# Two graph layers on one core: eight of twelve exponents on ScalarE, division spread over units, row sums between products, last cell in halves

## The chip, the core and the metric

The kernel runs on one core of a Trainium2 chip. A core has TensorE (PE; it multiplies matrices out of SBUF into the eight banks of PSUM, and PEld is its weight load), VectorE (DVE), ScalarE (ACT), GpSimd (POOL) and SyncE (SP, which here only issues transfers). Each engine takes its own instructions in order, and engines wait for each other on semaphores. The metric is the device time of one execution in microseconds (us); less is better.

## What is computed

A residual block with two attention layers over a graph of N = 4096 nodes with 128 features. The adjacency matrix `adj` is 4096 x 4096, about 1% full, of zeros and ones.

```python
h = relu(layernorm(x));  x = x + L0(h, adj)
h = relu(layernorm(x));  x = x + L1(h, adj, adj)

# L0: s = leaky(a_src[None, :] + a_dst[:, None]) * mask;  e = exp(s - max) * mask
#     elu(e / sum(e) @ (h @ W.T))
# L1: adjacency without its diagonal; dn = its diagonal
node_support = A @ h
edge_output  = gru(node_support, h, edge weights)
for each of 3 heads:
    hW = h @ gat_W[k];  hp = A @ hW
    e  = leaky(hp @ gat_a[k][:128])          # one score a node
    att = softmax over the neighbours j of row i of e[j];  head = att @ hW
edge_support = mean of the heads
node_output  = gru(edge_support, h, node weights)
return dn * edge_output + dn * node_output
```

All inputs and the output are float32.

## The kernel before

P = 128, T = 32 row tiles of 128 nodes, Q = 4, NG = 8 groups of four tiles, C = 8 chunks of 512 columns. The program is written by hand as two blocks, `front` (lines 112 to 710) and `back` (from line 712), each with a program for every engine. All engines meet at the border between the blocks; nothing of the second starts before everything of the first has ended. The transposed adjacency lies in SBUF as `mask` in eight bits. Order and waits are explicit.

**Front.** Norm and transposes of x and the first products (lines 615 to 652), then the first layer's weights and products (`rel` on ACT line 354, `w` on DVE line 555, float32 products on PE line 663), then A @ h (line 670), the scores `e` (line 678), transposes (line 709), and at the end a short chain on DVE and ACT from `e_all` (line 592) to the weights `pw` (line 383), the factors `g_all` and the exponent parts `kb`.

**Back, first part: row sums and mixing.** `exponents(r, j)` (lines 1102 to 1108) is a group of four products of 32 columns that lie beside each other in PE's array; 32 values of j give in one bank the power of two that every one of 2048 target nodes needs for its softmax sum. There are two rounds r. `mixed(j)` (line 1121) multiplies a tile of h with all three head matrices (float32, 384 columns) into one of four banks; DVE (line 968) or ACT (line 907) scales the result into `full`, ACT rounds it to 16 bits (line 913), DVE keeps the rest (line 973, `low`). Round 0 goes ahead of and between the first ten `mixed`; `row_factors(0)` (lines 976 to 981) turns its bank into row factors, which SP writes out and reads back as `nrow` (`keep_rows`, `rows`, lines 801 to 811).

**Back, second part: 64 units.** Unit n is chunk c = n // 8 of target nodes and row group r = n % 8 of four source tiles. For each of three heads k DVE multiplies mask and row factor (line 1005, 2048 elements a partition) into `uw[:, k]`, and then each of four tiles gets its exponent: a sum with `kb` and a maximum with zero in 16-bit integers. ACT does the first JA[k] = 2 of the four (line 921), DVE the other two (line 1012). PE then does 96 products a unit (line 1156) of 128 x 129. `uw` exists once a head: DVE's multiplication for the next unit waits for PE's products of the same head (`mm_done`). POOL's queue loads the mask of each unit into `m16`, two units deep. After chunk c, `drain` (lines 1015 to 1036) divides the heads' sums by their totals and adds the heads: one reciprocal and twelve small instructions, two tiles of four after the first unit of the next chunk, two after the second. Round 1 of `exponents` stands on PE ahead of units 1 to 4, eight groups each, and `row_factors(1)` on DVE after unit 5.

**Back, third part: the cells.** For q = 0 to 7: the gate products on PE, sigmoid and tanh on ACT, and on DVE `candidate` (lines 1054 to 1064), `blend` (1066 to 1072), the sum of the two cells `y_t` (1097), after PE's transposes `finish` (1074 to 1085), and a transfer out.

Of the kernel before, what the change touches and what calls it, by code (L numbers as in the profile page):

```python
# [24 lines left out]
ALU = mybir.AluOpType  # L25
# [17 lines left out]
def graph_layers(nc, x, adj_t, w0, w0_t, att_src, att_dst, gat_w, gat_w_t, gat_a,  # L43
                 e_wih_t, e_whh_t, e_bih, e_bhh, n_wih_t, n_whh_t, n_bih, n_bhh, out):
    P = 128
# [29 lines left out]
    with main:  # L75
# [16 lines left out]
        pw = sb("pw", [P, T, H], BF16)  # L92
# [19 lines left out]
        with ExitStack() as front:  # L112
# [19 lines left out]
            banks = ps("banks", [P, 8, 512], front)  # L132
# [129 lines left out]
            def _(pool):  # L262
                pool.memset(ident[:, :], 0.0).then_inc(id_ready, 1)
                pool.memset(off[:, :], 1.0).then_inc(off_ready, 1)
                pool.memset(b76[:, :], 76.0).then_inc(b76_ready, 1)
                pool.wait_ge(id_ready, 1)
# [18 lines left out]
            def _(act):  # L285
# [97 lines left out]
                act.activation(pw[:, :, :].rearrange("p t h -> p h t"), d_all[:, :, :], ACT.Exp,  # L383
# [230 lines left out]
            def _(pe):  # L614
# [31 lines left out]
                last.then_inc(wa_done, 1)  # L646
                pe.wait_ge(exp_out, 1)
# [4 lines left out]
                pe.transpose(bank[0][0:T, 0:P], rcol[:, :], ident[:, :]).then_inc(r_turned, 1)  # L652

# [40 lines left out]
                for c in range(C4, C):  # L694
# [9 lines left out]
                    for q in range(2 * (c - C4), 2 * (c - C4) + 2):  # L704
# [5 lines left out]
                        last.then_inc(ht_turned, 1)  # L710

        with ExitStack() as back:
# [4 lines left out]
            JA = (2, 2, 2)  # L717
            AS, VS = sum(JA), H * JG - sum(JA)
            G = 4
            rounds = C // G  # L720
            with ExitStack() as f_scope:
# [5 lines left out]
                pw_w = sb("pw_w", [P, T, 32], BF16, f_scope)  # L727
# [38 lines left out]
            banks = ps("gbanks", [P, 8, 512], back)  # L766
# [3 lines left out]
            gate_r, gate_z, gate_h, gate_i, _, p_y = (banks[:, k, :] for k in range(2, 8))  # L770

            steps = sem("f_steps")
            pw_ready, sums_done, rows_ready, rows_stored = sem("f_pw_ready"), sem("f_sums_done"), sem("f_rows_ready"), sem("f_rows_stored")
# [19 lines left out]
            y_stored = [sem("h_stored0"), sem("h_stored1")]  # L793
            block = back.enter_context(nc.Block())

            @block.sync
            def _(sp):
# [43 lines left out]
                keep_rows(0)  # L841
                rows(0)
# [29 lines left out]
                for q in range(NG):  # L872
                    if q + 2 < NG:
                        load(q + 2)
                    sp.wait_ge(y_ready, q + 1)
                    sp.dma_start(out_v[:, q * Q:(q + 1) * Q, :], y[:, q % 2, :, :]).then_inc(y_stored[q % 2], 16)
                sp.wait_ge(y_stored[0], 16 * (NG // 2))
                sp.wait_ge(y_stored[1], 16 * (NG // 2))
# [78 lines left out]
            def _(v):  # L957
# [25 lines left out]
                for j in range(T + 2):  # L983
                    if j < T and not on_act(j):
                        scaled(j)
# [266 lines left out]
```

## Time and profile before

| | us |
|---|---|
| median of 3 runs | 921.29 (919.96 to 924.05) |
| profiled execution, its time | 920.79 |
| profiled execution, its span from first to last instruction | 919.0 |
| busy: PE / DVE / ACT / POOL | 867.2 / 704.5 / 526.8 / 100.6 |
| first layer's products (line 663) start | 37.83 |
| border between the blocks | about 394 |
| last `mixed` done, first product of unit 0 | 431.6, 436.63 |
| last product of unit 63 | 819.75 |

In a row of the timeline the first number is the start in us, the second how long the group of instructions took; in square brackets stands how long the engine was idle ahead of it and what ended that. PE's matmuls are pipelined, so a busy PE need not be a PE at its peak. The granted clock (PEclk) is a share of full speed; TensorE has two levels, 1.2 and 2.4 GHz, which show as 0.5 and 1.0.

### The profile page before, as it was taken

Reading aid. Unit: us, or ns where it says so; the run is one execution under the profiler, and the core shown is the slowest. Engines: PE = TensorE matmul, PEld = TensorE weight load, DVE = VectorE, ACT = ScalarE, POOL = GpSimd, SP = SyncE. Lnnn points to the kernel's source line nnn. Section 1 sums busy time; section 2 is a strip of 40 time slices with the busy share of each in tenths; the row PEclk is TensorE's granted clock in tenths of the full one; section 3 lists DMA queues with packets and bytes.
Section 4 is the critical chain, followed back from the end, with each engine's and each line's share of the span. In section 5 each row is a group of like instructions: output and inputs, shape, how many; then the busy total and the mean of one; then the engine's idle time right before and its main releaser. Section 6 shows DMA issues by size and latency. Waiting matters only on the chain.

```text
span 919.0 us, 21828 instructions
## 1 busy us (share of the span) xinstructions
PE 867.2 (94%) x9497; PEld 725.8 (79%) x9497; DVE 704.5 (77%) x1273; ACT 526.8 (57%) x739; POOL 100.6 (11%) x143
## 2 busy tenths in 40 slices
PE   3799999999999999987999999999999999999996
PEld 2799999999984454523899999999999999984442
DVE  6777888998963000049789999999999999977886
ACT  3666688787842010037556767666666666654442
POOL 1623222000000000000011111111111111110000
PEclk9999999999999999989999999999999999999998
DMA  9899999990013012232234344383434343322441
GB/s 162 80 122 104 105 117 129 104 153 1 25 46 70 12 67 83 68 102 87 71 88 119 97 105 111 102 216 98 117 99 116 99 116 99 99 52 76 114 115 46
DMA packets 127086, 87.18 MB, mean 95 GB/s; under 512 B 9304, under 2 KB 122512, under 8 KB 126992
## 3 DMA queue, kind: packets, MB, share of 16 engines
q0 software_dynamic: 67712, 50.35, 36.5%
q1 hardware_dynamic: 59280, 35.46, 13.7%
q8 instruction: 74, 1.21, 0.6%
q14 instruction: 20, 0.16, 0.1%
HBM read 89.94 MB, written 12.62 MB: 112 GB/s over the span
## 4 chain that ended last, share of the span: by engine, by line
DVE 34%; PE 16%; issue 2%; DMA 1%; ACT 0%; DVEq 0%
DVE uw L1005 20%; DVE uw L1012 9%; PE gbanks L1156 7%; PE gbanks L1175 3%; PE gbanks L1176 3%; DVE att L1035 1%; PE gbanks L1189 1%; PE gbanks L1192 1%; DVE att L1032 1%; DMA m16c<-mask 1%; PE gbanks L1105 1%; PE gbanks L1199 0%; PE gbanks L1171 0%; DVE new L1060 0%; ACT new L943 0%
## 5 line engine op out<-in xcount | busy, mean ns | idle before, releaser
L1156 PE MATMUL gbanks<-xh,uw 128*128 128x129 f16 x6144 | 365.3, 221 | 16.1 <-ACT uw L921 16.1
L1156 PEld LDWEIGHTS gbanks<-xh,uw 128*128 128x128 bf16 x6144 | 359.4, 98 | 23.4 <-ACT uw L921 14.9
L921 ACT ACTIVATE uw<-uw,kb 128x512 int16<-128x512 bf16 x384 | 256.3, 714 | 127.2 <-DVE uw L1005 127.2
L1005 DVE TENSOR_TENSOR uw<-m16c,nrow 128x2048 bf16<-128x2048 bf16 x192 | 234.1, 1219 | 10.9 <-PE gbanks L1156 8.4
L663 PE MATMUL banks<-hx,w 128*128 128x129 f32 x2048 | 230.6, 276 | 2.7 <-DVE w L555 2.7
L663 PEld LDWEIGHTS banks<-hx,w 128*128 128x128 f32 x2048 | 230.4, 193 | 3.0 <-issue 3.0
L555 DVE SCALAR_TENSOR_TENSOR w<-rel,scal,mask 128x1024 f32<-128x1024 f32 x128 | 163.1, 1281 | 29.1 <-PE banks L663 18.5
L354 ACT ACTIVATE rel<-rrow,scal 128x1024 f32<-128x1024 f32 x96 | 116.9, 1235 | 28.0 <-DVE w L555 28.0
L1012 DVE TENSOR_SCALAR uw<-uw,kb 128x512 int16<-128x512 bf16 x384 | 118.6, 351 | 6.8
L670 PE MATMUL banks<-mask,h 128*128 128x512 fp8e4 x512 | 112.8, 383 | 0.0
L670 PEld LDWEIGHTS banks<-mask,h 128*128 128x128 f16 x512 | 50.5, 99 | 60.8 <-issue 2.2
L888 POOL DMA_DIRECT2D m16c<-mask x64 | 47.8, 746 | 366.4 <-DVE uw L1005 315.1
L592 DVE COPY e_all<-banks 128x96 f32<-128x96 f32 x1 | 0.3, 257 | 102.8 <-PE banks L678 102.8
L109 POOL DMA_DIRECT2D mask<-in_adj_t x64 | 48.1, 776 | 85.9 <-DMA mask<-in_adj_t 73.7
L375 ACT ACTIVATE st<-banks 128x512 f32<-128x512 f32 x8 | 4.8, 597 | 90.6 <-PE banks L670 76.5
L354 ACT ACTIVATE rel<-banks,scal 128x1024 f32<-128x1024 f32 x32 | 38.4, 1205 | 17.0 <-DVE w L555 15.3
L1176 PE MATMUL gbanks<-mask 128*128 128x512 f32 x64 | 32.7, 592 | 0.0
L943 ACT ACTIVATE new<-new,mask 128x512 f32<-128x512 f32 x16 | 11.5, 721 | 29.5 <-DVE new L1064 29.5
L1121 PE MATMUL gbanks<-uw,m16c 128*128 128x384 f32 x64 | 25.1, 513 | 1.2 <-ACT uw L907 0.6
L281 POOL PARTITION_ALL_REDUCE mx<-mx x1 | 0.4, 370 | 231.9 <-DVE mx L595 231.9
L913 ACT ACTIVATE xh<-uw 128x384 f16<-128x384 f32 x32 | 16.1, 520 | 15.3 <-DVE uw L968 14.6
L1176 PEld LDWEIGHTS gbanks<-mask 128*128 128x128 f32 x64 | 12.2, 190 | 15.3 <-issue 15.3
(148 smaller groups left out, 513.9 us busy)
## 6 DMA issues: line engine op xcount, KB each, us to landing
m16c<-mask POOLq DMA_DIRECT2D x64, 512.0 KB, 3.3
mask<-in_adj_t POOLq DMA_DIRECT2D x64, 256.0 KB, 39.7
nrow<-row_d SPq DMA_DIRECT2D x8, 384.0 KB, 3.6
xs<-in_x SPq DMA_DIRECT2D x8, 256.0 KB, 4.7
xg<-in_x SPq DMA_DIRECT2D x4, 512.0 KB, 7.9
x_d<-xg SPq DMA_DIRECT2D x4, 512.0 KB, 7.2
xg<-h_d SPq DMA_DIRECT2D x8, 256.0 KB, 3.7
sup_d<-st SPq DMA_DIRECT2D x8, 256.0 KB, 2.0
```

The costliest lines, as they stand in the source:

```text
L109: pool.dma_start(mask[:, g * JG1:(g + 1) * JG1, k * CW:(k + 1) * CW], adj_v[:, g * JG1:(g + 1) * JG1, k * CW:(k + 1) * CW]).then_inc(adj_i ...
L354: act.activation(rel[:, k % 2, :], rrow[:, c % 2, :] if c else wide, ACT.Relu, bias=nes[:, j:j + 1], scale=es2[:, j:j + 1]).then_inc(rel_d ...
L555: v.scalar_tensor_tensor(w[:, k % SLW, :], rel[:, k % 2, :], es[:, j:j + 1], mask[:, j, c * TB:(c + 1) * TB], ALU.add, ALU.mult).then_inc( ...
L663: last = pe.matmul(acc[c % 2][it // PER][:, at:at + F1], w[:, k % SLW, it * P:(it + 1) * P], hx[:, j, 0:F1], start=j == 0 and it % PER == ...
L670: last = pe.matmul(sacc[c], h2[:, j, part, :], mask[:, j, c * CW:(c + 1) * CW], start=j == 0 and part == 0, stop=j == T - 1 and part == 1)
L888: pool.dma_start(m16[:, n % 2, :, :], mask[:, r * JG:(r + 1) * JG, c * CW:(c + 1) * CW])\
L921: act.activation(uw[:, k, jt, :].bitcast(I16), uw[:, k, jt, :], ACT.Relu, bias=kb[:, k, j:j + 1]).then_inc(va_done, 1)
L1005: v.tensor_tensor(uw[:, k, :, :].rearrange("p j (t i) -> p j t i", i=P), m16[:, n % 2, :, :].rearrange("p j (t i) -> p j t i", i=P), nrow[ ...
L1012: v.tensor_scalar(uw[:, k, jt, :].bitcast(I16), uw[:, k, jt, :], kb[:, k, j:j + 1], 0.0, ALU.add, ALU.max).then_inc(vd_done, 1)
L1156: last = pe.matmul(acc[c % 2][:, it, k * F1:(k + 1) * F1], uw[:, k, jt, it * P:(it + 1) * P], xh[:, k, j, part, :], start=j == 0 and k == ...
L1175: pe.matmul(wide(bank), wi[:, g, :], x_t, start=True, stop=False)
L1176: pe.matmul(wide(bank), wh[:, g, :], hid, start=False, stop=True).then_inc(done, 1)
```

## The change

- **Units.** JA becomes (3, 3, 2): ACT does eight of a unit's twelve exponents, DVE four. The heads are taken in the order (2, 0, 1).
- **Division.** `drain` is called for one tile after each of the first four units of a chunk, no longer for two after each of the first two.
- **Row sums.** Round 1 no longer stands ahead of units 1 to 4: its first 22 groups stand one by one ahead of the last 22 `mixed`, the other ten behind the last. `mixed` has three banks for its results, no longer four. `row_factors(0)` comes after j = 14 (was 22), `row_factors(1)` after unit 1 (was 5), and SP writes the rows of round 0 out between its loads of h. The last two `low` come behind the first multiplication of unit 0.
- **Ahead of the border.** ACT writes the weights of the row sums at their place (`pw_w`, cleared by POOL at the start); DVE's clearing and copying of them after the border is gone. PE does the first eight groups of round 0 at the end of the front block.
- **Products that nobody reads** (`unread`) on PE: 33 after its first product, 10 and 12 around the products of line 649, 11 ahead of the border, each float32 128 x 128.
- **Last cell.** The node cell of q = 7 goes through candidate, tanh, blend, transposes, `finish` and the transfer in two halves of 256 columns.

```diff
@@ front, PE @@
+                def unread(n, at, of):
+                    for _ in range(n):
+                        pe.matmul(at[:, 0:P], of[:, :], of[:, :], start=True, stop=True)
...
+                unread(33, bank[7], w0_s)
...
+                unread(10, bank[7], ident)
                 pe.wait_ge(exp_out, 1)
...
+                unread(12, bank[5], ident)
                 pe.wait_ge(kept, NG)
...
+                unread(11, bank[3], ident)
+                pe.wait_ge(d_out, 1)
+                pe.wait_ge(e_done, C)
+                for j in range(E0):
+                    exponents(pe, 0, j)
@@ back @@
-            JA = (2, 2, 2)
+            JA = (3, 3, 2)
+            HEADS = (2, 0, 1)
@@ sync @@
                 for q in range(2, NG):
                     sp.wait_ge(wh_done, Q * (q - 1))
                     nodes(q)
-                keep_rows(0)
-                rows(0)
+                    if q == 5:
+                        keep_rows(0)
+                        rows(0)
@@ vector @@
-                step(v.memset(pw_w[:, :, :], 0.0))
-                v.tensor_copy(pw_w[:, :, 0:H], pw[:, :, :]).then_inc(pw_ready, 1)
...
-                    if n == 5:
+                    if n == 1:
                         row_factors(1)
-                    if c and r < 2:
-                        drain(c - 1, (2 * r, 2 * r + 1))
+                    if c and r < Q:
+                        drain(c - 1, (r,))
...
+                for a in range(2):
+                    last_candidate(a)
+                for a in range(2):
+                    last_blend(a)
+                for a in range(2):
+                    last_finish(a)
@@ tensor @@
-                    if j >= 4:
+                    if j >= 3:
...
-                    pe.matmul(banks[:, 4 + j % 4, 0:H * F], hv[:, q % 2, k * P:(k + 1) * P], gw,
+                    pe.matmul(banks[:, 5 + j % 3, 0:H * F], hv[:, q % 2, k * P:(k + 1) * P], gw,
```

How PE's row changes at the border between the blocks (line 709 or 731 is the front's last transposes, the branches are the border, 1105 or 103 the row sums, 651 the unread products, 1121 or 1189 `mixed`). Before:

```order
L709 MATMUL banks<-ident,xg 128x128 x8
L112 UNCONDITIONAL_BRANCH
L1100 UNCONDITIONAL_BRANCH
L1105 MATMUL gbanks<-mask,pw_w 32x512 x56
L1121 MATMUL gbanks<-uw,m16c 128x384
L1105 MATMUL gbanks<-mask,pw_w 32x512 x8
```

And PE at the same place after the change:

```order
L731 MATMUL banks<-ident,xg 128x128 x8
L651 MATMUL banks<-ident 128x128 x11
L103 MATMUL banks<-mask,pw_w 32x512 x32
L126 UNCONDITIONAL_BRANCH
L1176 UNCONDITIONAL_BRANCH
L103 MATMUL banks<-mask,pw_w 32x512 x24
L1189 MATMUL banks<-uw,m16c 128x384
```

Eleven unread products and eight of fourteen groups of four now stand ahead of the border, and six groups are left ahead of the first `mixed`.

PE from the tenth `mixed` to the units (line 1156 or 1229). Before:

```order
L1105 MATMUL gbanks<-mask,pw_w 32x512 x8
L1121 MATMUL gbanks<-uw,m16c 128x384 x23
L1156 MATMUL gbanks<-xh,uw 128x129 x96
L1105 MATMUL gbanks<-mask,pw_w 32x512 x32
L1156 MATMUL gbanks<-xh,uw 128x129 x96
```

PE after the change, at the tenth and eleventh `mixed`:

```order
L103 MATMUL banks<-mask,pw_w 32x512 x8
L1189 MATMUL banks<-uw,m16c 128x384
L103 MATMUL banks<-mask,pw_w 32x512 x4
L1189 MATMUL banks<-uw,m16c 128x384
L103 MATMUL banks<-mask,pw_w 32x512 x4
```

The run of 23 `mixed` is cut up; PE after the change at the last two of them and the units:

```order
L103 MATMUL banks<-mask,pw_w 32x512 x4
L1189 MATMUL banks<-uw,m16c 128x384
L103 MATMUL banks<-mask,pw_w 32x512 x4
L1189 MATMUL banks<-uw,m16c 128x384
L103 MATMUL banks<-mask,pw_w 32x512 x40
L1229 MATMUL banks<-xh,uw 128x129 x6144
```

The 22 `mixed` that stood in one run are now each parted from the next by a group of row sums, and the 64 units stand in one run.

DVE around the first division of a chunk (line 1005 or 1047 is the multiplication, 1012 or 1054 the exponents, the rest is `drain`). Before:

```order
L1012 TENSOR_SCALAR uw<-uw,kb 128x512 x2
L1021 TENSOR_SCALAR rden<-gbanks 128x12
L1023 RECIPROCAL rden<-rden 128x12
L1032 TENSOR_SCALAR att<-gbanks,rden 128x128 x2
L1035 SCALAR_TENSOR_TENSOR att<-gbanks,rden,att 128x128 x4
L1005 TENSOR_TENSOR uw<-m16c,nrow 128x2048
L1012 TENSOR_SCALAR uw<-uw,kb 128x512 x2
```

DVE at the same place after the change:

```order
L1054 TENSOR_SCALAR uw<-uw,kb 128x512 x2
L1063 TENSOR_SCALAR rden<-banks 128x12
L1065 RECIPROCAL rden<-rden 128x12
L1074 TENSOR_SCALAR att<-banks,rden 128x128
L1077 SCALAR_TENSOR_TENSOR att<-banks,rden,att 128x128 x2
L1047 TENSOR_TENSOR uw<-m16c,nrow 128x2048
L1054 TENSOR_SCALAR uw<-uw,kb 128x512
```

Three division instructions stand where six stood, and one exponent follows the multiplication of a unit's first two heads where two did.

## Rows read from the trace of the kernel before

**Rows 1.** Busy us by engine (instructions), granted clock, DMA share, GB/s, by stretch.

```profile
414.50:431.60 17.10, 15.55 (x43) 7.06 (x41) 17.07 (x38) 14.93 (x40) 0.01 (x1) 1.00 0.28 86
...
436.60:444.20 7.60, 7.57 (x100) 7.49 (x104) 6.90 (x12) 5.06 (x8) 0.74 (x1) 0.73 0.28 71
...
497.30:543.90 46.60, 45.34 (x768) 44.69 (x768) 45.61 (x87) 32.00 (x49) 5.94 (x8) 1.00 0.41 106
```

**Rows 2.** Groups by shape: busy us, mean ns of one, idle before and its releaser.

```profile
L1156 PE MATMUL gbanks<-xh,uw 128*128 128x129 f16 x6144 | 365.3, 221 | 16.1 <-ACT uw L921 16.1
...
L921 ACT ACTIVATE uw<-uw,kb 128x512 int16<-128x512 bf16 x384 | 256.3, 714 | 127.2 <-DVE uw L1005 127.2
```

**Rows 3.** Timeline of PE alone in the units (start, us, what, count, idle before).

```profile
504.26 39.44 PE L1156 MATMUL gbanks<-xh,uw 128*128 128x129 f16 x672 [1.00 <-ACT uw L921]
543.98 5.91 PE L1156 MATMUL gbanks<-xh,uw 128*128 128x129 f16 x96 [0.29 <-ACT uw L921]
...
785.90 33.85 PE L1156 MATMUL gbanks<-xh,uw 128*128 128x129 f16 x576 [1.00 <-ACT uw L921]
```

**Rows 4.** Timeline of ACT and DVE at the first division of a chunk.

```profile
539.40 1.33 ACT L921 ACTIVATE uw<-uw,kb 128x512 int16<-128x512 bf16 x2 [0.51 <-DVE uw L1005]
539.40 0.62 DVE L1012 TENSOR_SCALAR uw<-uw,kb 128x512 int16<-128x512 bf16 x2
...
540.40 0.61 DVE L1032 TENSOR_SCALAR att<-gbanks,rden 128x128 f32<-128x128 f32 x2
...
541.96 1.22 DVE L1005 TENSOR_TENSOR uw<-m16c,nrow 128x2048 bf16<-128x2048 bf16 x1
...
543.74 1.22 DVE L1005 TENSOR_TENSOR uw<-m16c,nrow 128x2048 bf16<-128x2048 bf16 x1
```

**Rows 5.** Timeline of PE and PEld in the mixing, and one block of row sums between units.

```profile
402.06 0.91 PE L1121 MATMUL gbanks<-uw,m16c 128*128 128x384 f32 x2
...
403.45 0.91 PE L1121 MATMUL gbanks<-uw,m16c 128*128 128x384 f32 x2
...
413.16 3.52 PEld L1121 LDWEIGHTS gbanks<-uw,m16c 128*128 128x128 f32 x12 [0.42 <-issue]
...
444.15 1.91 PE L1105 MATMUL gbanks<-mask,pw_w 128*32 128x512 fp8e4 x32
```

**Rows 6.** Timeline at the border; last row: DMA issue, KB, us to landing.

```profile
390.03 1.07 PE L709 MATMUL banks<-ident,xg 128*128 128x128 f32 x8
...
394.86 0.43 SPq L836 DMA_DIRECT2D uw<-in_gat_w  x1
...
395.48 5.26 PE L1105 MATMUL gbanks<-mask,pw_w 128*32 128x512 fp8e4 x56 [4.38 <-DVE pw_w L960]
...
uw<-in_gat_w SPq DMA_DIRECT2D x1, 192.0 KB, 5.1
```

**Rows 7.** Timeline: the load behind the last `mixed`, and unit 0's first products.

```profile
431.60 0.74 POOL L888 DMA_DIRECT2D m16c<-mask  x1 [35.63 <-PE gbanks L1121]
...
436.63 0.59 PE L1156 MATMUL gbanks<-xh,uw 128*128 128x129 f16 x4 [5.35 <-ACT uw L921]
```

**Rows 8.** Timeline of PE in the front; last row as in Rows 1.

```profile
14.28 2.29 PE L621 MATMUL banks<-ident,h 128*128 128x128 f32 x8 [8.73 <-ACT h L297]
...
32.93 2.05 PE L649 MATMUL banks<-ident,rcol 128*128 128x128 f32 x16 [2.29 <-ACT rcol L317]
...
37.83 9.36 PE L663 MATMUL banks<-hx,w 128*128 128x129 f32 x67 [2.74 <-DVE w L555]
...
38.00:40.00 2.00, 2.00 (x10) 2.00 (x11) 1.92 (x2) 2.00 (x2) 2.00 (x4) 0.50 1.24 110
```

**Rows 9.** The last cell's end on DVE, and an instruction of half its length.

```profile
908.36 0.75 DVE L1060 SCALAR_TENSOR_TENSOR new<-gbanks,mask,rg 128x512 f32<-128x512 f32 x1
...
915.54 0.69 DVE L1085 TENSOR_TENSOR y<-y,mask 128x512 f32<-128x512 f32 x1
...
L494 DVE TENSOR_TENSOR o<-banks,rden 128x256 f32<-128x256 f32 x4 | 1.7, 425 | 0.1
```

More of the change, by code:

```diff
@@ L91, in graph_layers, with exponents @@
         g_all = sb("g_all", [P, H, T], F32)
-        pw = sb("pw", [P, T, H], BF16)
+        pw_w = sb("pw_w", [P, T, 32], BF16)
+        banks = main.enter_context(nc.psum_tensor("banks", [P, 8, 512], F32))
+        pw_clear = sem("pw_clear")
+        G = 4
+        rounds = C // G
+        E0 = 8
+        def exponents(pe, r, j):
+            at = banks[:, 4 * r, :]
+            for g in range(G):
+                c = r * G + g
+                last = pe.matmul(at[32 * g:32 * (g + 1), :], pw_w[:, j, :], mask[:, j, c * CW:(c + 1) * CW],
+                                 start=j == 0, stop=j == T - 1, tile_position=(0, 32 * g))
+            return last
         mask_scope = ExitStack()
@@ L870, in load @@
                     residual(q)
-                for q in range(NG):
+                for q in range(NG - 1):
                     if q + 2 < NG:
@@ L906, in _ @@
                         for k in range(H):
[L907 removed]
+                            last = act.activation(full[:, j % 4, k, :], banks[:, 5 + j % 3, k * F:(k + 1) * F], ACT.Identity,
                                                   scale=g_all[:, k, j:j + 1])
@@ L915, in _ @@
                 for hk in range(NU * H):
-                    n, k = divmod(hk, H)
-                    r = n % G2
+                    n, o = divmod(hk, H)
+                    k, r = HEADS[o], n % G2
                     act.wait_ge(u_done, hk + 1)
-                    for jt in range(JA[k]):
+                    for jt in range(JA[o]):
                         j = r * JG + jt
@@ L953, in _ @@
                     rz(q, 1)
-                    squash(q, 1)
+                    if q + 1 < NG:
+                        squash(q, 1)
+                for a in range(2):
+                    act.wait_ge(half_i, a + 1)
+                    act.activation(new[:, 1, 1, part(a)], new[:, 1, 1, part(a)], ACT.Tanh, bias=bi[:, 1, 2:3])\
+                        .then_inc(half_t, 1)
             @block.vector
@@ L981, in row_factors @@
                     v.tensor_scalar(rt, rsi, -2048.0, 2048.0 * 255, ALU.mult, ALU.add).then_inc(rows_ready, 1)
-                for j in range(T + 2):
-                    if j < T and not on_act(j):
+                for j in range(T):
+                    if not on_act(j):
                         scaled(j)
@@ L1008, in unit @@
                                         ALU.mult).then_inc(u_done, 1)
-                        v.wait_ge(u_done, hk + 1)
-                        for jt in range(JA[k], JG):
+                        v.wait_ge(u_done, ho + 1)
+                        for jt in range(JA[o], JG):
                             j = r * JG + jt
@@ L1135, in _ @@
                     c, r = divmod(n, G2)
-                    if 1 <= n <= 4:
-                        if n == 1:
-                            pe.wait_ge(lo_ready, T)
-                        for j in range((n - 1) * G2, n * G2):
-                            exponents(1, j)
                     if n == G2:
@@ L1220, in _ @@
                     gates(2 * q + 1, wide(n_t[:, s, :]), h_t[s], wt[2], wt[3])
-                turn_back(NG - 1)
+                pe.wait_ge(y_ready, NG - 1)
+                for a in range(2):
+                    pe.wait_ge(half_sum, a + 1)
+                    for k in range(2):
+                        last = pe.transpose(p_half[a][:, k * P:(k + 1) * P],
+                                            y_t[:, 1, (2 * a + k) * P:(2 * a + k + 1) * P], ident[:, :])
+                    last.then_inc(half_turned, 1)
 def kernel(x, adj, L0_gnn_W, L0_gnn_attn_src, L0_gnn_attn_dst, L1_gnn_gat_W, L1_gnn_gat_a,
```

124 lines of the change are left out of this document (80 added, 44 removed).

## The prediction

> **What bounds the kernel now.** I read the stretches first, to see which engine has no room in each. In the 64 units DVE is busy 45.61 us of a chunk's 46.60, PE 45.34, ACT only 32.00 [rows 1]. The timeline of PE alone then tells whose pace that is: between two divisions PE does 672 products, seven units, without a pause in 39.44 us, so 5.63 a unit is its own pace [rows 3]. It pauses only around the divisions, 0.29 and 1.00 us a chunk [rows 3], and always for an exponent; these pauses sum to 16.1 us, 5.35 of them ahead of unit 0 [rows 2, 7], which leaves 10.75 inside the units. DVE needs 1.78 us a head, 5.34 a unit [rows 4], so it keeps up until `drain` comes. The units run from 436.63 to 819.75 (785.90 + 33.85), 383.1 us [rows 3, 7]. They are 64 x 5.63 = 360.6 of PE's own pace, 10.75 of pauses, 4 x 1.91 = 7.6 of row sums [rows 5], 1.9 because unit 0 ran at a granted clock of 0.73, taking 7.57 for 5.63 [rows 1], and 2.2 of slower first units (5.91 behind a pause, rows 3).
>
> In the mixing PE sets the first ten steps, DVE the last 22: there DVE is busy 17.07 of 17.10 us [rows 1].
>
> **The change part by part**, against the profiled execution's own time, 920.8 us (the median is 0.5 above it).
>
> *Units.* Two exponents leave DVE. Two cost it 0.62 [rows 4], so a unit falls from 5.34 to 4.72. A division of two tiles takes from 540.40 to 541.96, 1.56 us for six instructions that overlap [rows 4]; of one tile three instructions wait for one another, 0.35 each by half of the first pair's 0.61 with its overlap, so about 1.1. The four units behind a chunk then need 5.8 of DVE, PE 5.63: an overrun of 0.2 each, and about 0.4 once for the reciprocal (from 539.40 + 0.62 to 540.40), 1.1 in all. Before, two units overran by 5.34 + 1.56 - 5.63 = 1.3 each and 0.4, 3.0 in all, and PE paused 1.29; so what is ready ahead absorbs 1.7. The third exponent on ACT comes 0.62 after the second (two take 1.33, one 0.71, rows 2 and 4) and takes 0.6 off that. 1.1 against 1.1: I take a pause of 0.4 a chunk, bounds 0 and 1.29. Seven chunks make 2.8; the 1.7 us of pauses beyond 7 x 1.29 I leave, since the loads that cause irregular ones stay. That is 4.5 for 10.75.
>
> ACT gets eight exponents: 8 x 0.62 and 0.09 more at the head of each of three groups is 5.2 us, below 5.63. So PE stays the bound. Unit 0 gains its clock (1.9), since PE works to the end of the mixing, but waits 0.8 for the second head, behind two `low` and ACT's third exponent. Row sums leave the units: 7.6. Units after: 360.6 + 4.5 + 0.8 = 365.9, against 383.1: **-17.2**.
>
> *Mixing.* The row sums that left stand now between the products. With two groups a step takes 403.45 - 402.06 = 1.39 [rows 5]. A product alone takes 0.59 (six in 3.52, rows 5), a group 0.24 (eight in 1.91), so two groups and a product are 1.07, and 0.32 is lost in going from the one kind to the other and back. With one group a step is 0.59 + 0.24 + 0.32 = 1.15. The 22 steps took 17.6 (from 413.16 + 0.84 to 431.6, rows 5 and 7), DVE's pace, 0.80 a step; now PE sets 1.15, 25.3: **+7.7**. Bounds: 0.83 a step without the loss, +0.7; 1.39 if one group costs as much as two, +13.0. I take the middle, as each of its three terms is measured beside this place. The third bank less costs nothing at 1.15: three steps are 3.5 us for a product and its scaling. The Trainium skill, page "TensorEngine Tiling (Array Packing)", section Key Properties, says that changing the tiling mode drains TensorE; that is a rule against this move, and by it the loss stays whole however few groups stand between. The trace agrees with a loss of 0.32 a step; no row here shows one group alone.
>
> SP's wait for `row_factors(0)` now holds back two later loads of h; at 1.15 a step four steps pass before the first is needed, and I take nothing. The ten last groups (2.4 us) lie beside DVE's scaling, `low` and first multiplication. From the last product to unit 0 it was 5.0 us [rows 7]; without two `low` and the wait for rows it is 0.9 for two instructions, 1.26 for the multiplication, 0.73 and some 0.3 of semaphores, 3.2: **-1.8**.
>
> *Border.* The eight groups do not save 3 us, since the first `mixed` (402.06 - 1.39 = 400.67) hardly waited for them: the head matrices, issued at 394.86, land 5.1 later, at 400.0 [rows 6]. What counts is when that transfer is issued, and it waits for all engines. PE's transposes end at 391.1 [rows 6]; eleven unread products at 0.26 (eight in 2.05, rows 8) and eight groups at 0.24 bring it to 395.8, some 1.6 later than the engines met before. The matrices come at 401.6, the first `mixed` too: **+0.9**. PE idles some 3.8 us ahead of it. Behind 4.38 idle us the first groups ran at half pace, 5.26 us for 14 [rows 6], and behind 2.74 the clock was 0.50 [rows 8]. So the first steps of the mixing will be slow; before, that fell on groups that hid behind the transfer. Unit 0 lost 1.9 that way; with the switching unchanged I take **+1.5**, bounds 0 and 1.9.
>
> *Front.* The first layer's products began behind 2.74 idle us at a clock of 0.50 [rows 8], and PE is the bound there. Kept busy, PE saves about the 1.9 that unit 0 lost; twelve products at 0.26 end at about 38.2 instead of 37.83, 0.4 late: **-1.5**, bounds +0.4 and -1.9. The 33 products lie in 8.73 idle us [rows 8]: at 0.26 they need 8.6, at half clock in part up to 2 us more, but what follows then runs faster; 0, bounds 0 and +1. The ten ahead of line 649 need 2.6 where 2.29 were idle [rows 8]: 0, at most +0.3.
>
> *Last cell.* DVE's chain from 908.36 to 916.23 is 7.9 us with waits for ACT and PE [rows 9]. In halves it has sixteen instructions without those waits, 0.43 to 0.48 each [rows 9], 7.3; the last transfer is half as large: **-0.8**, bounds 0 and -1.2.
>
> Sum: -17.2 + 7.7 - 1.8 + 0.9 + 1.5 - 1.5 - 0.8 = -11.2, so **909.6 us**.
>
> **The rivals.** *(a) Going between the two kinds costs nothing* when one group stands alone: 0.83 a step, 902.6. For it: the products of a group are independent of the ones before. Against it: 0.32 is lost in each of ten equal steps.
>
> *(b) One group costs as much as two*, a step stays 1.39: 914.9. For it: the loss might lie in waiting for the last product of either kind. Against it: eight groups in a row run at 0.24.
>
> *(c) The change does not do in the units what it says*: the pauses stay at 10.75, since one tile's division is a chain and ACT's third exponent comes late. Then -17.2 becomes -10.9 and the time 915.9. For it: by my count DVE's overrun and the reserve are equal. Against it: DVE's total falls by 5 us a chunk.
>
> *(d) ScalarE becomes the bound, and the kernel slower.* Place: the three exponents of a head. If they don't overlap, each takes its whole 0.71 [rows 2], and with 0.1 for each of three heads' starts a unit is 6.0 instead of 5.63; 64 x 0.37 less the 4.5 of pauses that hide in it is +19: 929. It decides from about 0.70 an exponent, and costs the whole gain at 0.73. Against it: the pair takes 1.33, not 1.43, in every unit [rows 4]. The Trainium skill, page "ScalarE: Activation LUTs", section Rules for kernel authors, says to put maximum and addition on VectorE, not ScalarE; that rule would not have moved them. The trace agrees in the prices (0.71 against 0.31), but the engine with room is ScalarE.
>
> **How the numbers follow.** The forecast, 905 to 914, has 0.50; (a) 0.16; (b) 0.11; (c) 0.11; (d) 0.07; 0.05 is left for what I don't see. The range 901 to 918 leaves out (d), the rest and the far edges of (a) and (c). A measurement of this kernel can tell about 0.5%, 4.6 us, from no change: faster is below 916.2. Forecast, (a), nearly all of (b) and half of (c) make 0.81; half of (c) and a little of (b) and the rest 0.12; (d) 0.07.
>
> **What would show it.** Right: 5.63 to 5.70 us a unit in stretches of eight units; 1.15 us between starts of `mixed` from the eleventh on; the first `mixed` about 1 us after the old place, at half clock; about 7.3 us from the last cell's candidate to its last sum. Wrong: steps of 0.8 in the mixing (a), ACT without idle time in the units (d), PE's idle time ahead of line 1229 above 8 us (c). Most would be off if PE's pace in the units were not its own, but set by pairs of exponents; then a unit could change with their number.

## The result and the profile after

The changed kernel takes **906.95 us** (median of 4 runs, 905.2 to 909.55), the kernel before, executed beside it, 920.97 (919.96 to 924.05): a ratio of 0.9838, 95% interval 0.9814 to 0.9863. The forecast was 909.6, range 901 to 918. The profiled execution has a span of 906.3 us, before 919.0.

The page's part on the chain that ended last (share of the span by engine, then by line), after the change:

```profile
PE 54%; DVE 1%; DMA 0%; issue 0%; ACT 0%; SPq 0%; DVEq 0%
```

And before:

```profile
DVE 34%; PE 16%; issue 2%; DMA 1%; ACT 0%; DVEq 0%
```

The chain does not reach back to the start of the execution, so its shares add up to little over half. Before, it ran 20% of the span through DVE's multiplication (line 1005) and 9.5% through its exponents (line 1012); now DVE has 1% of all, and the units' products (line 1229) have 40%. The stretches that answer to [rows 1] (stretch, its length, then busy us and instructions of PE, PEld, DVE, ACT, POOL, and the granted clock, DMA share, GB/s):

```profile
414.50:431.60 17.10, 17.10 (x90) 5.96 (x90) 13.05 (x28) 11.90 (x30) 0.00 (x0) 1.00 0.26 79
...
442.40:449.80 7.40, 7.14 (x112) 6.44 (x113) 7.22 (x11) 6.63 (x11) 0.74 (x1) 1.00 0.29 73
497.30:543.00 45.70, 45.70 (x771) 44.62 (x769) 42.88 (x71) 39.93 (x65) 5.93 (x8) 1.00 0.41 108
398.00:400.00 2.00, 1.50 (x2) 0.46 (x2) 0.00 (x0) 0.00 (x0) 0.00 (x0) 0.64 1.16 323
400.00:402.00 2.00, 2.00 (x11) 0.64 (x10) 0.56 (x1) 0.52 (x1) 0.00 (x0) 0.50 0.01 2
```

The mixing has gone from DVE's pace (17.07 of 17.10 us) to PE's, the first unit runs at full clock (0.73 before), and a chunk without row sums in it takes 45.70 us instead of 46.60. The last two rows are the price at the border: the first products of the mixing at a clock of 0.64 and 0.50.

Answering to [rows 2], the units' groups by shape (busy, mean ns, idle before and its releaser):

```profile
L1229 PE MATMUL banks<-xh,uw 128*128 128x129 f16 x6144 | 365.8, 220 | 1.1 <-DVE xh L1012 0.8 <-ACT uw L957 0.3
...
L957 ACT ACTIVATE uw<-uw,kb 128x512 int16<-128x512 bf16 x512 | 319.9, 708 | 45.2 <-DVE uw L1047 44.3
```

PE's idle time ahead of the units' products is 1.1 us, 16.1 before. And the timeline of PE from the border to the units, with the issue of the head matrices' transfer (SPq) and the load behind the last `mixed` (POOL), answering to [rows 3, 5, 6, 7] (start, length, what, count, idle before):

```profile
394.47 1.48 PE L103 MATMUL banks<-mask,pw_w 128*32 128x512 fp8e4 x24 [0.32 <-PEq L126]
394.80 0.43 SPq L867 DMA_DIRECT2D uw<-in_gat_w  x1
398.50 1.61 PE L1189 MATMUL banks<-uw,m16c 128*128 128x384 f32 x2 [2.56 <-DMA uw<-in_gat_w]
...
402.87 0.91 PE L1189 MATMUL banks<-uw,m16c 128*128 128x384 f32 x2
...
413.75 0.91 PE L1189 MATMUL banks<-uw,m16c 128*128 128x384 f32 x2
414.60 0.40 PE L103 MATMUL banks<-mask,pw_w 128*32 128x512 fp8e4 x4
414.93 0.91 PE L1189 MATMUL banks<-uw,m16c 128*128 128x384 f32 x2
...
439.20 2.34 PE L103 MATMUL banks<-mask,pw_w 128*32 128x512 fp8e4 x40
439.59 0.74 POOL L924 DMA_DIRECT2D m16c<-mask  x1 [43.93 <-PE banks L1189]
442.37 2.24 PE L1229 MATMUL banks<-xh,uw 128*128 128x129 f16 x32 [0.82 <-DVE xh L1012]
444.87 363.56 PE L1229 MATMUL banks<-xh,uw 128*128 128x129 f16 x6112 [0.26 <-ACT uw L957]
```

A step of the mixing with one group takes 414.93 - 413.75 = 1.18 us. Behind the first 32 products the units are one row of 363.56 us: PE's row shows no pause again. The stages, cut at the same events before and after (the last `mixed` counts as done when POOL's load behind it starts):

| stage | before | after | difference | forecast |
|---|---|---|---|---|
| start to the end of the front's last transposes | 391.10 | 389.86 | -1.2 | -1.5 |
| from there to the first `mixed` | 9.57 | 8.64 | -0.9 | +0.9 |
| half clock in the first two steps (4.37 instead of 2 x 1.39) | 0 | 1.6 | +1.6 | +1.5 |
| rest of the mixing | 30.9 | 39.5 | +8.6 | +7.7 |
| last `mixed` to unit 0 | 5.0 | 2.8 | -2.2 | -1.8 |
| 64 units | 383.1 | 366.1 | -17.0 | -17.2 |
| cells, to the last instruction | 99.25 | 97.87 | -1.4 | -0.8 |
| sum | 919.0 | 906.3 | -12.7 | -11.2 |

### The profile page after: what moved, and what is told of

It reads as the page before. It is cut to its first block, busy times and chain, and to the rows that moved or that the text cites. A ratio compares the mean times of both kernels' runs of the same rounds, so it can differ in the third digit from the quotient of the medians.

```text
span 906.3 us, 22108 instructions
## 1 busy us (share of the span) xinstructions
PE 886.2 (98%) x9629; PEld 736.6 (81%) x9629; DVE 682.4 (75%) x1151; ACT 592.3 (65%) x868; POOL 101.2 (11%) x144
## 4 chain that ended last, share of the span: by engine, by line
PE 54%; DVE 1%; DMA 0%; issue 0%; ACT 0%; SPq 0%; DVEq 0%
PE banks L1229 40%; PE banks L1189 3%; PE banks L1248 3%; PE banks L1249 3%; PE banks L1262 2%; PE banks L1265 2%; PE banks L103 1%; DMA uw<-in_gat_w 0%; PE banks L1244 0%; PE banks L1272 0%; DVE uw L1047 0%; DVE xh L1012 0%; DVE cell L1143 0%; DVE cell L1142 0%; DVE y L1153 0%
## 5 line engine op out<-in xcount | busy, mean ns | idle before, releaser
L1229 PE MATMUL banks<-xh,uw 128*128 128x129 f16 x6144 | 365.8, 220 | 1.1 <-DVE xh L1012 0.8
L1229 PEld LDWEIGHTS banks<-xh,uw 128*128 128x128 bf16 x6144 | 357.4, 98 | 9.8 <-ACT uw L957 2.4
L957 ACT ACTIVATE uw<-uw,kb 128x512 int16<-128x512 bf16 x512 | 319.9, 708 | 45.2 <-DVE uw L1047 44.3
L368 ACT ACTIVATE rel<-rrow,scal 128x1024 f32<-128x1024 f32 x96 | 116.9, 1236 | 28.1 <-DVE w L570 28.1
L1054 DVE TENSOR_SCALAR uw<-uw,kb 128x512 int16<-128x512 bf16 x256 | 84.7, 352 | 6.8
L1189 PE MATMUL banks<-uw,m16c 128*128 128x384 f32 x64 | 30.4, 557 | 2.6 <-DMA uw<-in_gat_w 2.6
L1249 PE MATMUL banks<-mask 128*128 128x512 f32 x64 | 32.7, 592 | 0.0
L1007 DVE TENSOR_TENSOR uw<-banks,g_all 128x384 f32<-128x384 f32 x22 | 12.3, 557 | 17.6 <-PE banks L1189 16.5
```

The costliest lines, as they stand in the source:

```text
L368: act.activation(rel[:, k % 2, :], rrow[:, c % 2, :] if c else wide, ACT.Relu, bias=nes[:, j:j + 1], scale=es2[:, j:j + 1]).then_inc(rel_d ...
L957: act.activation(uw[:, k, jt, :].bitcast(I16), uw[:, k, jt, :], ACT.Relu, bias=kb[:, k, j:j + 1]).then_inc(va_done, 1)
L1054: v.tensor_scalar(uw[:, k, jt, :].bitcast(I16), uw[:, k, jt, :], kb[:, k, j:j + 1], 0.0, ALU.add, ALU.max).then_inc(vd_done, 1)
L1189: pe.matmul(banks[:, 5 + j % 3, 0:H * F], hv[:, q % 2, k * P:(k + 1) * P], gw, start=True, stop=True).then_inc(wh_done, 1)
L1229: last = pe.matmul(acc[c % 2][:, it, k * F1:(k + 1) * F1], uw[:, k, jt, it * P:(it + 1) * P], xh[:, k, j, part, :], start=j == 0 and o == ...
L1249: pe.matmul(wide(bank), wh[:, g, :], hid, start=False, stop=True).then_inc(done, 1)
```

## The experiments

Every kernel is the changed one with one edit, or with two where that is said. Each ratio is to executions of the kernel before beside it, in three groups (medians 921.73, 922.32 and 922.63).

**Six exponents on ScalarE again.** What are the two moved exponents worth?

```diff
-            JA = (3, 3, 2)
+            JA = (2, 2, 2)
```

> The changed kernel with six exponents a unit on ScalarE and six on VectorE, as before the change. Theory (exponents carry the gain in the units): VectorE needs 5.34 a unit and 1.14 more in each of four, 47.7 us a chunk against 45.7, so the units take about 379 instead of 366 and the whole 919 to 921. Rival (the spread division carries it): the units stay at 366 to 369, the whole at 907 to 910.

Measured 920.13, ratio 0.9984 (0.9967 to 1.0001): with the other parts kept, the whole gain is gone. In the units, by line:

```profile
L1229 PE MATMUL banks<-xh,uw 128*128 128x129 f16 x6144 | 367.5, 220 | 13.6 <-ACT uw L957 13.4
```

PE waits 13.4 us for exponents again, and the units take 380.1 us (440.8 to 820.9) instead of 366.1. Without the two exponents a unit the units lose 14 us, and all other parts together bring next to nothing.

**Row sums back into the units.** What is the move of round 1 worth by itself?

```diff
-                    else:
-                        exponents(pe, 1, j - (T - 12) // 2)
                     mixed(j)
...
+                    if 1 <= n <= 4:
+                        for j in range((n - 1) * G2, n * G2):
+                            last = exponents(pe, 1, j)
...
-                    if n == 1:
+                    if n == 5:
                         row_factors(1)
```

> The changed kernel with the second round of row sums back ahead of units 1 to 4. Theory (the move pays its way only just): the last 22 steps of the mixing go back from 1.17 to 0.80 us (-8.2), the units get 7.6 of row sums and a first unit at half clock (+1.9): about +1.3, so 907 to 910. Rival (the move is a large part of the gain): 912 to 916.

Measured 908.99, ratio 0.9852 (0.9824 to 0.9881): by the medians the move is worth some 2 us, but the interval overlaps that of the changed kernel. The rival, 912 to 916, is out. The forecast's three terms on it (7.6 and 1.9 off the units, 7.7 on the mixing) give the same, -1.8. Its timeline of PE at unit 0, and the clock there:

```profile
437.00 8.29 PE L1231 MATMUL banks<-xh,uw 128*128 128x129 f16 x96 [3.58 <-DVE xh L1012]
445.22 1.91 PE L103 MATMUL banks<-mask,pw_w 128*32 128x512 fp8e4 x32
...
436.00:440.00 4.00, 3.00 (x29) 3.03 (x30) 3.90 (x7) 3.23 (x6) 0.00 (x0) 0.50 0.16 39
```

Unit 0 starts 5.4 us earlier than in the changed kernel, but behind 3.58 idle us at half clock (8.29 us for what takes 5.76 later), and four blocks of 1.91 us follow.

**Four groups of row sums at a time.** Is the loss in the mixing paid per group, or per change from one kind of product to the other?

```diff
-                    else:
-                        exponents(pe, 1, j - (T - 12) // 2)
+                    elif (j - (T - 12) // 2) % 4 == 0:
+                        for i in range(4):
+                            exponents(pe, 1, j - (T - 12) // 2 + i)
                     mixed(j)
```

> The changed kernel with the second round's groups between the products in blocks: four ahead of every fourth product instead of one ahead of each. Theory: of a step's 1.17 us 0.34 is lost in going from one kind of product to the other and back; with 6 such changes instead of 22 the last 22 steps take about 20.7 us instead of 25.7, the whole about 902. Rival: the time lies in the groups themselves, or blocks starve VectorE with three banks: 25 us or more, no gain (906 to 909).

Measured 905.0, ratio 0.9821 (0.9786 to 0.9857): the median alone does not part it from the changed kernel. The timeline of PE does:

```profile
414.18 1.05 PE L103 MATMUL banks<-mask,pw_w 128*32 128x512 fp8e4 x16
415.16 2.85 PE L1189 MATMUL banks<-uw,m16c 128*128 128x384 f32 x8
417.93 1.05 PE L103 MATMUL banks<-mask,pw_w 128*32 128x512 fp8e4 x16
```

Four steps take 417.93 - 414.18 = 3.75 us. Four products and four groups are 4 x (0.59 + 0.24) = 3.32; the loss is 0.43 for the whole block, against 4 x 0.34 = 1.36 for four steps of the changed kernel. So it is paid per change. The Trainium skill, page "TensorEngine Tiling (Array Packing)", section Key Properties, says that a change of tiling mode drains TensorE; the trace agrees with that in a loss of 0.34 to 0.43 us for going there and back. The groups of round 1, with the products among them, take 23.6 us (414.18 to 437.79), 28.1 in the changed kernel (413.43 to 441.54). Of the 4.5 us saved 2.3 are left at the start of unit 0, because the half clock behind the border cost 1.4 us more in this profile and unit 0 waited 0.7 us longer for DVE.

**Division over eight units.** The forecast's division still pauses PE; one head less at a time should not.

```diff
-                    if c and r < Q:
-                        drain(c - 1, (r,))
+                    if c:
+                        drain(c - 1, (r // 2,), ((0, 1), (2,))[r % 2])
```

(`drain` takes the heads to divide as a third argument.)

> The changed kernel with the division spread over all eight units of the next chunk (two instructions a tile, then one) instead of four units. Theory: in the changed kernel VectorE sets the pace of the four units that carry a division, 5.86 us each against TensorE's own 5.59; with at most two division instructions a unit VectorE needs about 5.4, so every unit goes at 5.59 and the units fall from 366 to about 359.5 us, the whole by 6.5 to about 900.5. Rival: ScalarE's third exponent sets the mean of 5.72 a unit; then nothing moves (906 to 908).

Measured 925.75, ratio 1.0051 (1.0031 to 1.0071). Theory and rival both missed: it is 19 us slower than the changed kernel, and slower than the kernel before. DVE and SP at a chunk's end in its timeline:

```profile
525.86 0.34 DVE L1077 SCALAR_TENSOR_TENSOR att<-banks,rden,att 128x128 f32<-128x128 f32 x1
526.23 0.32 SPq L847 DMA_DIRECT2D att_d<-att  x1
526.59 0.43 SPq L841 DMA_DIRECT2D nrow<-row_d  x1
530.53 1.23 DVE L1047 TENSOR_TENSOR uw<-m16c,nrow 128x2048 bf16<-128x2048 bf16 x1 [4.33 <-DMA nrow<-row_d]
```

The rows read as a chain. DVE ends the chunk's last division; SP, which had waited for that division, issues the last store; only then, since SP takes its instructions in order, comes the load of the next chunk's row factors (`rows(c + 2)` stands behind `store(c)`); DVE's next multiplication needs them and sits idle for 4.33 us. Six such waits make 24.8 us. In the changed kernel the division ends four units before the chunk does, and the load has landed long before it is needed.

**The same, with the load moved up.** The test of that chain, one edit on top of the last:

```diff
                         sp.dma_start(att_d[:, c * Q + it, :], result(c, it))\
                             .then_inc(stored[it % 2], 16)
+                        if it == 0 and c + 2 < C:
+                            rows(c + 2)
...
                     store(c)
-                    if c + 2 < C:
-                        rows(c + 2)
```

> The division over eight units as in the run drain8, but SP issues the load of the row factors of chunk c + 2 right behind the first of the four stores of chunk c, no longer behind the last. Theory, that drain8 lost its time because this load stood on SP behind a store that now waits for the last unit's division (DVE waited 24.8 us for nrow there): that wait goes, a unit with one or two division steps keeps PE's 5.59 us, a chunk takes 44.9 instead of 45.70, the units some 360.5 instead of 366.1, and the time is 901 to 903. Rival, that the division late in a chunk is itself what costs (PE waits for the banks of the chunk before, or the units go at DVE's pace anyway): 906 or more, with idle time of DVE or PE that remains.

Measured 899.85, ratio 0.9759 (0.9722 to 0.9796): 26 us faster than the run without the second edit, 7 faster than the changed kernel. What DVE's multiplication waits for (us, times, longest), and PE's products of the units:

```profile
DVE uw L1047 <- PE banks L1229: 7.1, 31, 0.2
...
L1229 PE MATMUL banks<-xh,uw 128*128 128x129 f16 x6144 | 358.5, 220 | 1.1 <-DVE xh L1012 0.8 <-ACT uw L957 0.3
```

No wait for the row factors is left, and the products are busy 358.5 us, 365.8 in the changed kernel, with the same mean of 220 ns and the same idle time of 1.1. So 7.3 us of the changed kernel's "busy" PE were waits that PE's row does not show. The row of its weight loads does, in the changed kernel first, then here:

```profile
L1229 PEld LDWEIGHTS banks<-xh,uw 128*128 128x128 bf16 x6144 | 357.4, 98 | 9.8 <-ACT uw L957 2.4 <-issue 1.3
L1229 PEld LDWEIGHTS banks<-xh,uw 128*128 128x128 bf16 x6144 | 357.6, 98 | 2.3 <-issue 1.3 <-ACT uw L957 0.9
```

The loads are busy equally long, and 7.5 us of idle time between them are gone.

**Division in two units, as before.** What is the spreading over four units worth?

```diff
-                    if c and r < Q:
-                        drain(c - 1, (r,))
+                    if c and r < 2:
+                        drain(c - 1, (2 * r, 2 * r + 1))
```

> The changed kernel with the division back at two tiles after each of a chunk's first two units. By DVE's overrun a unit with a two-tile division needs 4.79 + 1.56 us, the first 0.4 more, against PE's 5.59: 1.9 a chunk over against 1.5 with one tile after each of four units, and 1.0 of these 1.5 is what shows (45.70 against 8 x 5.59). Theory, that only the overrun counts and the spreading is worth little: 2 to 3 us more than the changed kernel, 908 to 910. Rival, that the spreading carries the units' gain: the pauses of the kernel before come back, 10.75 us against some 7, and the chain of one unit does more: 912 or more. Other rival, no difference: 906 to 907.5.

Measured 911.13, ratio 0.9888 (0.9852 to 0.9924): about 4 us slower than the changed kernel by the medians, between the expected 908 to 910 and the 912 of the rival. PE's timeline around a division:

```profile
492.08 6.05 PE L1229 MATMUL banks<-xh,uw 128*128 128x129 f16 x96 [0.29 <-ACT uw L957]
498.46 39.59 PE L1229 MATMUL banks<-xh,uw 128*128 128x129 f16 x672 [0.32 <-ACT uw L957]
```

Pauses of 0.3 us are back, but more than half of the loss is again inside rows that look busy: 6.05 us for a unit, and 39.59 for seven, 5.66 each, against 5.60 (358.5 / 64) where nothing holds PE.

**Nine exponents on ScalarE.** The fourth rival's price, measured.

```diff
-            JA = (3, 3, 2)
+            JA = (3, 3, 3)
```

> Nine exponents of a unit on ScalarE, three on VectorE. It prices the fourth rival of the prediction (ScalarE as the bound). With 0.62 an exponent behind the first and some 0.09 at each of three starts a unit on ScalarE is 9 x 0.62 + 0.27 = 5.85 us, over PE's 5.59 and over the mean of 5.72 now: 64 x 5.85 = 374 against 366, so 914 to 916. If the exponents did not overlap (0.71 each) a unit were 6.4 us and the time some 950. If ScalarE's starts hide fully (5.58 a unit), the lighter VectorE would make it faster: 901 to 904.

Measured 899.78, ratio 0.9766 (0.973 to 0.9801). The theory (914 to 916) is wrong; the time lies just below the case in which ScalarE's starts hide. ACT in the units, in its timeline:

```profile
489.00 44.47 ACT L957 ACTIVATE uw<-uw,kb 128x512 int16<-128x512 bf16 x72 [0.51 <-DVE uw L1047]
```

72 exponents in one run, eight units, take 44.47 us, 0.618 each, and at a head's start nothing is added. Nine are 5.56 us, just below PE's own 5.60: ScalarE just does not become the bound. Its idle time in the units is down to 3.6 us (45.2 in the changed kernel). The Trainium skill, page "ScalarE: Activation LUTs", section What ACT_TABLE_LOAD costs, gives about 93 ns by which activations in a row overlap; the trace agrees with 0.707 (the mean length of one) - 0.618 = 89 ns. With the lighter DVE the division no longer holds PE: the products are busy 358.6 us, as with the division over eight units.

**Without the unread products.** Do the 66 products hold the clock up?

```diff
-                unread(33, bank[7], w0_s)
-                unread(10, bank[7], ident)
-                unread(12, bank[5], ident)
-                unread(11, bank[3], ident)
```

> The changed kernel without any of the 66 products that nobody reads. Theory, that idle time ahead lowers the granted clock: the first layer's products start at 37.8 with a clock near 0.5 for their first 2 to 4 us, so the front is 1.2 to 1.9 longer; at the border the first groups run at half pace, but no eleven products stand ahead of them, so the border is within 1 us of the changed kernel's: 907.5 to 909.5. Rival, that the clock there doesn't depend on these products: front and total unchanged or 0.4 shorter, 906 to 907.

Measured 910.27, ratio 0.9873 (0.984 to 0.9905), 3 us slower than the changed kernel by the medians and somewhat more than the expected 907.5 to 909.5. Clock where the first layer's products begin (columns as above):

```profile
38.00:40.00 2.00, 1.49 (x7) 1.52 (x8) 1.92 (x3) 1.66 (x3) 2.00 (x4) 0.50 1.22 108
40.00:42.00 2.00, 2.00 (x11) 2.00 (x11) 2.00 (x2) 1.84 (x2) 2.00 (x4) 0.50 1.25 105
42.00:44.00 2.00, 2.00 (x11) 2.00 (x10) 1.41 (x2) 1.61 (x3) 2.00 (x4) 0.50 1.24 104
```

Behind 2.64 idle us the clock stays at 0.50 for six us. The layer's products end 3.1 us later than in the changed kernel (270.06 against 267.00). In the kernel before it was 1.2 (268.24), since there the clock rose earlier behind the row of [rows 8]:

```profile
40.00:42.00 2.00, 2.00 (x14) 2.00 (x13) 1.81 (x3) 1.84 (x3) 2.00 (x4) 0.68 1.25 104
42.00:44.00 2.00, 2.00 (x20) 2.00 (x19) 1.53 (x2) 1.73 (x2) 2.00 (x4) 1.00 1.24 107
```

In the changed kernel the three stretches have a clock of 1.00. The two profiled spans differ by only 0.7 us (907.0 and 906.3): the profile without the unread products happens to lack two later falls of the clock that the changed kernel's has, at 340 us and at the first `mixed`.

**Row sums behind the border again.** Did the eight groups ahead of it buy anything?

```diff
-        E0 = 8
+        E0 = 0
...
-                unread(11, bank[3], ident)
-                pe.wait_ge(d_out, 1)
-                pe.wait_ge(e_done, C)
-                for j in range(E0):
-                    exponents(pe, 0, j)
```

> The changed kernel with all fourteen groups of row sums behind the border again, and without the eleven unread products ahead of it. It asks what the eight groups ahead of the border are worth, and when the head matrices land. Then PE is done 3 to 4 us before the border and DVE's short chain sets it: its end at 392.35 in the changed kernel, and 0.9 more as before the change, make 393.3 instead of 394.43. Theory, that the first `mixed` waits for the later of transfer and groups: the matrices land at 397.3 if they take 3.7 us and at 398.7 if 5.1; the groups end at 396.7 at full clock and at 398.6 if the idle time ahead of them halves it, as in the kernel before; so the first `mixed` at 397 to 398.7 instead of 398.50, and any half clock has passed by then: 904.5 to 907. Rival, that work moved ahead of the border saves its own length, 8 x 0.24 and more: 909 or more.

Measured 907.54, ratio 0.9833 (0.98 to 0.9866), no difference from the changed kernel. PE at the border:

```profile
391.71 5.40 PE L103 MATMUL banks<-mask,pw_w 128*32 128x512 fp8e4 x56 [3.52 <-PEq L126]
397.04 0.91 PE L1184 MATMUL banks<-uw,m16c 128*128 128x384 f32 x2
```

From the end of the transposes (387.12 + 1.07 = 388.19) to the first `mixed` it is 8.85 us, 8.64 in the changed kernel. The groups run at half pace behind the idle time, and the head matrices, issued at 392.04 and 4.7 us under way, land at about the time when the groups end. The first `mixed` then run at full clock. Where the changed kernel pays 1.6 us of half clock there, as its profile does, the early groups cost some 1.4 us instead of buying any. The rival, that work ahead of the border saves its own length, is out.

**Last cell in one piece.** What do the two halves save? `candidate`, `blend` and `finish` take the whole last cell again in place of the two halves:

```diff
-                for a in range(2):
-                    last_candidate(a)
-                for a in range(2):
-                    last_blend(a)
-                for a in range(2):
-                    last_finish(a)
+                    candidate(q, 1)
+                    blend(q, 1)
...
+                finish(NG - 1)
```

> The changed kernel with the last cell in one piece. Read from the profile, from the last candidate to the last sum on DVE: theory 7.7 to 7.9 us against 7.04 in halves, the time 0.6 to 0.9 longer by the stage. Rival, the halves give nothing: 7.0 to 7.2.

One execution, 908.83. Its chain on DVE, then that of the changed kernel:

```profile
896.57 0.75 DVE L1093 SCALAR_TENSOR_TENSOR new<-banks,mask,rg 128x512 f32<-128x512 f32 x1
...
903.75 0.69 DVE L1118 TENSOR_TENSOR y<-y,mask 128x512 f32<-128x512 f32 x1
```

```profile
897.03 0.48 DVE L1133 SCALAR_TENSOR_TENSOR new<-banks,mask,rg 128x256 f32<-128x256 f32 x1
...
903.65 0.42 DVE L1155 TENSOR_TENSOR y<-y,mask 128x256 f32<-128x256 f32 x1
```

From 896.57 to 904.44 it is 7.87 us; in halves it was 7.04 (897.03 to 904.07). From there to the last instruction it is 2.7 us against 2.2. The halves save 0.8 and, with the last transfer, 0.4 more.

**Two edits together.** Division over eight units with the load moved up, and row sums in blocks of four.

> Two edits together: the division over eight units with the row factors loaded behind the first store (as in drain8_rows, 899.85 in its call), and the row sums between the heads' products in blocks of four groups (as in mix_blocks, where four steps took 3.75 us for 4.68). They lie in different stages, the units and the mixing, and PE sets the pace in both. Theory: the gains add. Six changes from one kind of product to the other and back instead of 22 save 5, the blocks' own waits give 1 to 2 back: 896 to 898. Rival: earlier units wait for something else at their start (the mask's load, the last `low`), and the mixing's gain is lost there: 899.5 or more.

Measured **894.86** (5 runs, 893.92 to 896.61), ratio 0.970 (0.9674 to 0.9726): the gains add, and it beats both kernels. From the first `mixed` to unit 0 it takes 38.5 us (396.73 to 435.21), against 42.3 in the run with the first edit alone (396.41 to 438.68); neither had the half clock there.

## Why the prediction was right, and where it was wrong

**Which engine sets the pace** held. PE is the bound in units and mixing, without the two exponents the whole gain is gone, and rivals (c) and (d) are out. (c)'s time did not come, though what the division costs, 7.3 us as told below, lies about midway between the forecast's 4.5 and its 10.75. (d) is refuted even with one exponent more on ScalarE; its limits of 0.70 and 0.73 an exponent leave out the 0.1 for each head's start that its own sum has, with which they would be 0.67 and 0.70. Nor is the gain the exponents' alone: with them moved, taking back the spread division, the place of the row sums or the unread products costs some 4, 2 and 3 us by the medians, so the parts do not simply add. The exponents alone, in the kernel before, were not run; nor were the order of the heads, the third bank and the place of the weights tried by themselves.

**The units' term** is right to 0.2 us by luck: three errors cancel. The forecast took PE's own pace as 5.63 from 672 products without a pause [rows 3]. It is 5.60 (358.5 / 64), which makes 2 us less over 64 units. It took 0.8 us for the wait for the second head in unit 0, which was 0.26. And it took 4.5 us of pauses; the division still costs 7.3. That shows as no pause of PE, but in DVE's row of starts. DVE's timeline of the changed kernel, from unit to unit with a division step, then without:

```profile
491.51 1.22 DVE L1047 TENSOR_TENSOR uw<-m16c,nrow 128x2048 bf16<-128x2048 bf16 x1
...
495.80 0.62 DVE L1054 TENSOR_SCALAR uw<-uw,kb 128x512 int16<-128x512 bf16 x2
496.33 0.35 DVE L1074 TENSOR_SCALAR att<-banks,rden 128x128 f32<-128x128 f32 x1
496.71 0.73 DVE L1077 SCALAR_TENSOR_TENSOR att<-banks,rden,att 128x128 f32<-128x128 f32 x2
497.37 1.22 DVE L1047 TENSOR_TENSOR uw<-m16c,nrow 128x2048 bf16<-128x2048 bf16 x1
...
520.92 1.23 DVE L1047 TENSOR_TENSOR uw<-m16c,nrow 128x2048 bf16<-128x2048 bf16 x1 [0.18 <-PE banks L1229]
...
526.51 1.23 DVE L1047 TENSOR_TENSOR uw<-m16c,nrow 128x2048 bf16<-128x2048 bf16 x1 [0.18 <-PE banks L1229]
```

With a division step a unit takes 497.37 - 491.51 = 5.86 us with DVE never idle; without, 526.51 - 520.92 = 5.59 with DVE waiting for PE. The forecast's 5.8 of DVE against 5.63 of PE was nearly that; the step that failed is "what is ready ahead absorbs 1.7". Four overruns of 0.27 and 0.4 for the reciprocal are 1.5 a chunk, and 7.3 / 7 = 1.0 of it arrives. Its sign that would have told of failure, idle time ahead of line 1229, could not see this on PE's row; the weight loads' row shows it.

**Mixing.** 1.17 a step for 1.15: the loss of going there and back is whole with one group, as the forecast chose; (a) and (b) are out. It measured +8.6 for +7.7: the 22 steps make 0.5 of the difference, and the step of the tenth product, which grew from 0.84 to 1.17, the rest. From the last `mixed` to unit 0 it was 2.8 for the 3.2 of the forecast.

**Border.** The step "they land 5.1 after issue" failed. The matrices took 3.7 us (issued at 394.80, the first `mixed` at 398.50). That is 1.4 of the 1.8 us by which the term differs, -0.9 instead of +0.9; the other 0.4 is that their issue came 1.2 us later behind the transposes than before (4.94 against 3.76), not 1.6. That the eight groups buy nothing held (the run with the groups behind the border). Why the same transfer takes 5.1 us in the kernel before, 4.7 with all fourteen groups behind the border, and 3.5 to 4.0 where six stand there, was not tried further.

**The half clock** at the first steps came as forecast, 1.6 for 1.5, but only in some executions. Behind 2.4 to 2.9 idle us the profiles of the runs with six exponents, nine exponents, the division in two units or in eight (with and without the load moved up), no unread products, the last cell in one piece, and both edits together show a clock of 1.00 there; the changed kernel's and those with row sums in blocks of four and back in the units show 0.50. With blocks of four it cost 3.0 us. The term should have been a range of 0 to 3 with no middle, so that 1.5 came out is luck.

**Front and last cell** were right in kind. -1.2 and -1.4 for -1.5 and -0.8; the run without unread products shows that the clock carries the first, and the run with the last cell in one piece splits the second into 0.8 on DVE and 0.4 behind it, with the transfer, which the forecast named without a number of its own; 0.2 stay open.

## What to carry to other kernels

Before moving work later on one engine, list what waits for its result on an in-order queue and what is queued behind that wait: a division over eight units that was 26 us too expensive became a gain by moving one load three instructions up. A row of hundreds of matmuls without idle time is no proof of the engine's own pace; read the idle time of its weight loads beside it, or lighten its feeder once (one more exponent elsewhere) and see whether "busy" shrinks. And where two kinds of products alternate, pay the change once per block.

## What the hardware showed that was not expected

- ScalarE's exponents lose nothing at the start of a group as long as the next group's data is ready: 72 in a row at 0.618 us, where one lasts 0.707.
- The granted clock also falls inside a long busy stretch, in some executions. For A @ h between 340 and 350 us, the changed kernel's row first, then that of the kernel with nine exponents:

```profile
340.00:350.00 10.00, 10.00 (x43) 4.45 (x42) 0.00 (x0) 1.08 (x2) 0.00 (x0) 0.83 0.33 105
```

```profile
340.00:350.00 10.00, 10.00 (x50) 4.75 (x49) 0.00 (x0) 1.08 (x2) 0.00 (x0) 1.00 0.33 105
```

The program is the same there. Seven of the thirteen profiles, the kernel before among them, show 0.83 to 0.86 there, six show 1.00; 0.83 for ten us is some 1.7 us by the end of them. Just ahead PE did 32 score products of three columns (3.63 us) and eight transposes, in all of them alike; why the clock falls in some and not in others stays open. Together with the half clock behind the border this makes about 3 us, and more where that lasts longer, between one execution and the next, as much as several of the terms above; they can be told only from the stages, not from one time.
